# Column maxima read from PSUM, the first weight splits in the dispatch stage, and the combine stage begun ahead of the last expert

**Profiler page.** The page is one execution under the profiler, slowest core; times in us unless marked ns, Lnnn a source line. Parts: engine busy times, 40 slices in busy tenths (PEclk is TensorE's granted clock), DMA queues, the critical chain, the costliest instruction groups (busy, mean ns, idle before and its releaser), DMA issues.

```text
span 593.4 us, 11881 instructions
## 1 busy us (share of the span) xinstructions
PE 548.5 (92%) x3880; PEld 506.5 (85%) x3880; DVE 472.6 (80%) x1338; ACT 393.6 (66%) x1054; POOL 322.2 (54%) x327
## 2 busy tenths in 40 slices
PE   6889999999999999999898997999779999969998
PEld 3778999999999899999786766899658788869998
DVE  5788878788888879896859996877798999965553
ACT  3876969696887859596834536477476667555552
POOL 7363754444554554533549879774088999810000
PEclk9899999999999999999999998999889999989999
DMA  8602000000110000000003332050077888614552
GB/s 212 201 2 72 2 2 2 1 2 1 34 58 2 2 2 2 1 2 2 2 20 158 150 134 108 20 199 1 2 276 256 285 281 267 231 35 147 177 176 71
DMA packets 35372, 53.36 MB, mean 90 GB/s; under 512 B 6157, under 2 KB 21457, under 8 KB 35313
## 3 DMA queue, kind: packets, MB, share of 16 engines
q1 hardware_dynamic: 35313, 52.61, 26.5%
HBM read 42.12 MB, written 10.49 MB: 89 GB/s over the span
## 4 chain that ended last, share of the span: by engine, by line
PE 59%; DVE 19%; POOL 8%; ACT 6%; issue 6%; DMA 1%; SPq 0%; DVEq 0%; POOLq 0%; ACTq 0%
PE ps L1458 8%; PE ps L1326 8%; PE ps L1387 8%; DVE w_gu_low L876 7%; PE ps L1277 6%; PE ps L1258 5%; PE ps L1310 5%; PE ps L1358 4%; PE ps L1289 3%; PE ps L1312 2%; POOL prob L599 2%; PE ps L1447 2%; DVE eo_high L1139 2%; ACT expo L730 2%; DVE hid L1126 1%
## 5 line engine op out<-in xcount | busy, mean ns | idle before, releaser
L599 POOL TENSOR_TENSOR prob<-expo,prec 128x512 f32<-128x512 f32 x64 | 66.9, 1045 | 97.3 <-DVE prec L992 96.1
L730 ACT ACTIVATE expo<-expo,nmin 128x154 f32<-128x154 f32 x256 | 106.2, 423 | 4.1 <-DVE nmin L981 3.6
L981 DVE CUSTOM_DVE_ANT_0 expo<-ps,maskb 128x154 f32<-128x154 f32 x256 | 69.2, 313 | 11.8 <-PE ps L1277 11.4
L660 POOL TENSOR_TENSOR wkq_low<-w_raw,wkq_high 128x1024 fp32r<-128x1024 f32 x16 | 51.3, 3209 | 27.5 <-ACT wkq_high L688 27.5
L1277 PE MATMUL ps<-kbd,qT_high 128*128 128x308 f32 x256 | 61.2, 323 | 0.3 <-ACT qT_high L669 0.3
L1001 DVE TENSOR_TENSOR pT_low<-ps,pT_high 128x512 fp32r<-128x512 f32 (+1 forms) x96 | 57.4, 598 | 4.2 <-ACT pT_high L744 3.8
L744 ACT CAST pT_high<-ps 128x512 fp32r<-128x512 f32 (+1 forms) x96 | 49.1, 515 | 15.5 <-PE ps L1289 11.8
L669 ACT ACTIVATE oT_high<-ps,bv_c 128x256 fp32r<-128x256 f32 x64 | 29.9, 468 | 36.8 <-PE ps L1312 36.8
L730 ACT ACTIVATION_READ_ACCUMULATOR expo<-expo,nmin 128x1 f32 x256 | 50.2, 196 | 0.0
L876 DVE TENSOR_TENSOR w_gu_low<-w_raw,w_gu_high 128x1024 fp32r<-128x1024 f32 x18 | 46.9, 2616 | 1.2 <-ACT w_gu_high L688 1.2
L1277 PEld LDWEIGHTS ps<-kbd,qT_high 128*128 128x128 f32 x256 | 40.1, 191 | 0.8 <-issue 0.5
(11 more groups left out here) (215 smaller groups left out, 1806.8 us busy)
## 6 DMA issues: line engine op xcount, KB each, us to landing
logits_dram<-lsb SPq DMA_DIRECT2D x16, 512.0 KB, 2.6
w_raw<-in_L_ffn_Wg_dram SPq DMA_DIRECT2D x16, 512.0 KB, 3.9
w_raw<-in_L_ffn_Wu_dram SPq DMA_DIRECT2D x16, 512.0 KB, 4.5
w_raw<-in_L_ffn_Wd_dram SPq DMA_DIRECT2D x16, 512.0 KB, 4.3
lraw<-logits_dram SPq DMA_DIRECT2D x16, 512.0 KB, 3.7
out_dram<-outb SPq DMA_DIRECT2D x16, 128.0 KB, 1.7
x<-in_x_dram SPq DMA_DIRECT2D x1, 1792.0 KB, 12.8
wk_raw<-in_L_xattn_Wk_dram SPq DMA_DIRECT2D x2, 512.0 KB, 5.0
```

The source lines that it names most:

```text
L599: pool.tensor_tensor(prob[:, n % 2, :, heads, :], expo[:, n % 2, pp, :, :, 0:P], prec[:, n % 2, pp].unsqueeze(3).to_broadcast([P, 2, 2, P] ...
L660: pool.tensor_tensor(low, w_raw[:, i % RAW].rearrange("p (k n) -> p k n", k=KD if w == 0 else FT), high, ALU.subtract).then_inc(gate_low i ...
L730: ins = act.activation(row, row, ACT.Exp, scale=-1.0, bias=nmin[:, n % 2, pp, j, h:h + 1], accum_out=psums[:, n % 2, pp, j, h:h + 1])
L981: ins = dve.tensor_tensor_reduce(out=expo[:, n % 2, pp, j, h, :], in0=ps[:, s % NS, h * SK:(h + 1) * SK], in1=maskb[:, (2 * (n // QUADS) + ...
```

**Old kernel.**

| what | before |
|---|---|
| median of 3 runs (lowest, highest) | 595.6 us (593.63, 595.86) |
| profiled execution, its span | 595.16 us, 593.4 us |
| busy over the span: PE, DVE, ACT, POOL | 548.5, 472.6, 393.6, 322.2 us |
| logits, 320 to 330 us: PE, DVE, ACT, POOL busy; granted clock | 9.99, 9.80, 5.48, 9.76 us; 1.00 |
| dispatch, 400 to 415 us: the same | 15.00, 11.25, 11.18, 6.96 us; 1.00 |
| end of the dispatch, 415 to 430 us | 10.73, 11.15, 6.88, 0.00 us; 0.82 |
| first experts, 430 to 445 us | 11.92, 14.94, 11.47, 13.10 us; 0.84 |
| experts, 475 to 480 us | 4.73, 4.92, 3.21, 5.00 us; 1.00 |
| first combine tiles, 530 to 540 us | 9.03, 4.59, 2.63, 0.00 us; 0.83 |
| combine, 560 to 575 us | 15.00, 7.77, 8.88, 0.00 us; 1.00 |

**Computes.**

```python
def expert_layer(x):                       # after the attention layer; x: 2 x 1024 x 256
    x = layernorm(x, norm_g, norm_b)
    se = layernorm(slot_embeds, slot_g, slot_b) * scale            # 16 experts x 64 slots x 256
    logits = einsum("bnd,esd->bnes", x, se)
    dispatch = softmax(logits, axis=1)                             # over the 1024 tokens: column maxima
    combine = softmax(logits.reshape(b, n, 1024), axis=-1)         # over the 1024 slots: row maxima
    slots = einsum("bnd,bnes->besd", x, dispatch)
    gate = gelu(einsum("besd,edf->besf", slots, Wg) + bg)          # Wg, Wu: 16 x 256 x 512
    up = einsum("besd,edf->besf", slots, Wu) + bu
    eout = einsum("besf,efo->beso", gate * up, Wd) + bd            # Wd: 16 x 512 x 256
    return einsum("bns,bso->bno", combine, eout.reshape(b, 1024, 256))

x = x + cross_attention(layernorm(x), ctx, ctx, mask)              # 16 heads of 64, 154 keys
x = x + expert_layer(layernorm(x))
```

**Modification.**

- The column maxima are taken from PSUM in two halves of 512 columns, as are ScalarE's copies; a PSUM bank is free for the tile after next once its maximum is taken.
- The splits of the first two experts' weights and the bias row are events of the last dispatch steps (W, B), and the first expert's GU stands right behind the last sT. Splits of weights that lie where the tokens' halves are wait for the dispatch product that reads them last.
- The first three combine tiles are made from lsb in place in dispatch steps 9 to 11 instead of from a load after the experts.
- At the end both transposes of combine tile 0 and 7 of its 8 parts (COa) precede what needs the last expert; the last expert's down weights go into a buffer of the gate weights.
- The product that adds a bias row reads its selector as a broadcast column instead of a stored 128-column matrix.
- Buffers move to make room (weights where the tokens' halves were, one buffer for gate and output), and the shifts of the engines' orders are set anew.

```diff
-SLOTS_HEAD = [('H', 0), ('MX', 1, 0), ('H', 1), ('D', 0), ('MX', 1, 1), ('MB', 1, 0)]
-LATER_SLOTS_ACT = {('E', 0): 4, ('E', 1): 4, ('E', 2): 7}
-LATER_SLOTS_DVE = {'L': 1, 'A': 4}
-LATER_SLOTS_POOL = {'E': 1.5}
-LATER_EXPERTS_ACT = {'C': 2}
-LATER_EXPERTS_DVE = {'HT': -2, 'GU': -1}
+FIRST_LOW_DVE = ((0, 2), (1, 0))
+FIRST_AT = {9: [('C', 0)], 10: [('C', 1)], 11: [('C', 2)], 12: [('W', 0, 0)], 13: [('B', 0), ('W', 0, 1)], 14: [('W', 0, 2), ('B', 1), ('W', 1, 2)]}
+SLOTS_TAIL = [
+    ("sT", 15), ("GU", 0), ("W", 1, 0), ("W", 1, 1),
+]
+EXPERTS_TAIL = [
+    ("HT", 14), ("EO", 13), ("CT", 0, 0), ("HT", 15), ("CT", 0, 1), ("EO", 14), ("EO", 15), ("COa", 0),
+]
+SLOTS_HEAD = [
+    ("H", 0), ("MX", 1, 0), ("H", 1), ("D", 0), ("MX", 1, 1), ("MB", 1, 0),
+]
+LOGITS_AT = {8: [('MX', 0, 0)], 10: [('MB', 0, 0), ('MX', 0, 1)], 12: [('MB', 0, 1)], 13: [('E', 0)], 14: [('E', 1)], 15: [('E', 2)]}
+LATER_SLOTS_ACT = {
+    "GU": 3.5, ("E", 0): 4, ("E", 1): 4, ("E", 2): 7, "sT": 2,
+}
+LATER_SLOTS_DVE = {
+    "GU": 3.5, "L": 1, "A": 4, "E": 1, ("C", 2): 0.5,
+}
+LATER_SLOTS_POOL = {
+    "E": 1.5, ("C", 0): 1, ("L", 14): -4, ("L", 13): 0.5, "L": 0.5, ("C", 1): 2, ("E", 8): 3.5,
+}
+LATER_EXPERTS_ACT = {
+    "C": 2, ("EO", 14): -0.5,
+}
+LATER_EXPERTS_DVE = {
+    "HT": -2, "GU": -1, "C": -0.5,
+}
...
-        logits += {TB: [("MX", 0, 0)], TB + 2: [("MB", 0, 0), ("MX", 0, 1)], TB + 4: [("MB", 0, 1)],
-                   TB + 5: [("E", 0)], TB + 6: [("E", 1)], TB + 7: [("E", 2)]}.get(i, [])
+        logits += LOGITS_AT.get(i, [])
     slots = list(SLOTS_HEAD)
     for n in range(B * ST):
         slots += [("H", n + 2)] * (n + 2 < B * ST) + [("E", n + 3)] * (n + 3 < B * ST) + [("D", n + 1)] * (n + 1 < B * ST)
         slots += [("A", TILES - A_LATE + n)] * (n < A_LATE)
-        slots += [("MB", 1, 1)] * (n == 0) + [("sT", n)]
-    experts = [("GU", 0)]
-    for e in range(E):
-        experts += [("GU", e + 1)] * (e + 1 < E) + [("HT", e)] + [("EO", e - 1)] * (e >= 1)
-    experts.remove(("EO", E - 2))
-    experts.remove(("HT", E - 1))
-    experts += [("C", 0), ("C", 1), ("HT", E - 1), ("EO", E - 2), ("CT", 0, 0), ("CT", 0, 1), ("EO", E - 1)]
-
-    pieces = [(e, w) for e in range(2) for w in range(3)]
-    for kind, e, *_ in experts:
+        slots += [("MB", 1, 1)] * (n == 0) + [("sT", n)] * (n + 1 < B * ST) + FIRST_AT.get(n, [])
+    slots += SLOTS_TAIL
+    experts = []
+    for e in range(E - 2):
+        experts += [("GU", e + 1), ("HT", e)] + [("EO", e - 1)] * (e >= 1)
+    experts += [("GU", E - 1)] + EXPERTS_TAIL
+
+    pieces = [ev[1:] for ev in slots if ev[0] == "W"]
+    assert sorted(pieces) == [(e, w) for e in range(2) for w in range(3)]
+    for kind, e, *_ in [("GU", 0)] + experts:
         if e + 2 < E and kind == "GU":
             pieces += [(e + 2, 0), (e + 2, 1)]
-        elif e + 2 < E and kind == "EO":
+        elif kind == "GU" and e + 2 == E:
+            pieces += [(E - 1, 2)]
+        elif e + 3 < E and kind == "EO":
             pieces += [(e + 2, 2)]
     piece_no = {piece: i for i, piece in enumerate(pieces)}
...
     combine = []
     for i in range(TILES):
-        combine += [("CT", i + 1, 0), ("CT", i + 1, 1)] * (i + 1 < TILES) + [("C", i + 2)] * (i + 2 < TILES)
+        combine += [("CT", i + 1, 0), ("CT", i + 1, 1)] * (i + 1 < TILES) + [("C", i + 2)] * (1 <= i < TILES - 2)
         combine += [("CO", i)]
 
...
+    x2, x2_at = [], []
+    for half in ("high", "low"):
+        x2_at.append(-(-nc.sbuf_base // 32) * 32)
+        x2.append(sb(lg, "x2_" + half, [P, TILES, DN], F32R))
+    colmax_at = -(-nc.sbuf_base // 32) * 32
     colmax = sb(lg, "colmax", [P, B, ES])
+    nb_b = sb(lg, "nb_b", [P, B, ES])
     den = sb(lg, "den", [P, 2])
-    nb_b = sb(lg, "nb_b", [P, B, ES])
...
+    lraw = sb(ex, "lraw", [P, 3, ES])
+    raw_at = -(-nc.sbuf_base // 32) * 32
     w_raw = sb(ex, "w_raw", [P, RAW, 1024])
     BW = 2 * F + D
-    b_raw = sb(ex, "b_raw", [E, BW])
+    b_row = sb(ex, "b_row", [P, BW], F32R)
     gate = sb(ex, "gate", [P, F])
-    eo = halves(ex, "eo", [P, B, ST, D])
-    w_gu = halves(ex, "w_gu", [P, 2, 2, KD, F])
-    hT = halves(ex, "hT", [P, 2, FT, P])
-    lraw = sb(ex, "lraw", [P, 3, ES])
-    outb = sb(ex, "outb", [P, 2, D])
+    outb = gate[:].rearrange("p (s d) -> p s d", s=2)
+    eo = [sb(ex, "eo_high", [P, B, ST, D], F32R)]
+
+    w_gu = [nc.alloc_sbuf_tensor_at("w_gu_" + half, [P, 2, 2, KD, F], F32R, offset=at)
+            for half, at in zip(("high", "low"), x2_at)]
+
+    b_raw = nc.alloc_sbuf_tensor_at("b_raw", [E, BW], F32, offset=colmax_at + 4 * ES)
+    sb(ex, "under_weights", [P, (colmax_at - nc.sbuf_base) // 4])
+    eo.append(sb(ex, "eo_low", [P, B, ST, D], F32R))
     ex.close()
     w_d = [w[:, :, :].rearrange("p r (f d) -> p r f d", f=FT) for w in wkq]
-    b_pick = small("b_pick", 0, 0, [P, E, P], F32R)
-    b_row = small("b_row", 1, 0, [P, BW], F32R)
-    hid = small("hid", 1, BW, [P, 2, F])
-    cb = ExitStack()
-
-    combT = halves(cb, "combT", [P, 2, ST, P])
-    cb.close()
+    b_pick = small("b_pick", 0, 2 * TB * P, [P, E], F32R)
+    hid = small("hid", 0, 0, [P, 2, F])
+    hT = [small("hT_high", 1, 0, [P, 2, FT, P], F32R), small("hT_low", 1, 2 * F, [P, 2, FT, P], F32R)]
+
+    comb = nc.alloc_sbuf_tensor_at("comb", [P, 2, 2, ST, P], F32R, offset=raw_at)
+    combT = [comb[:, :, h] for h in range(2)]
...
 
     def weight_piece(e, w):
 
+        if (e, w) == (E - 1, 2):
+
+            return [w_gu[s][:, E % 2, 0].rearrange("p k n -> p (k n)").rearrange("p (f d) -> p f d", f=FT)
+                    for s in range(2)]
         return [(w_gu[s][:, e % 2, w] if w < 2 else w_d[s][:, e % 2]) for s in range(2)]
...
         for i, (e, w) in enumerate(pieces):
+            if i == RAW - 1:
+
+                sp.wait_ge(d_shift, B * ST)
+                sp.wait_ge(amax_ready, TB + 1)
...
+            elif ev[0] == "W" and ev[1:] not in FIRST_LOW_DVE:
+                weight_low(ev[1], ev[2])
+
+        def weight_low(e, w):
+
             i = piece_no[e, w]
             pool.wait_ge(w_high, i + 1)
             high, low = weight_piece(e, w)
             pool.tensor_tensor(low, w_raw[:, i % RAW].rearrange("p (k n) -> p k n", k=KD if w == 0 else FT), high,
-                               ALU.subtract).then_inc(gate_low if w == 0 else down_low, 1)
+                               ALU.subtract).then_inc(low_made(e, w)[0], 1)
+
+        for ev in order_pool + later(logits + slots, LATER_SLOTS_POOL):
+            step(ev)
+        for e, w in pieces[6:]:
+            if w != 1:
+                weight_low(e, w)
 
 
...
             act.wait_ge(d_raw[i % RAW], 16 * (i // RAW + 1))
             if e >= 2:
 
-                act.wait_ge(gu_full, e - 1) if w < 2 else wait_done(act, ("EO", e - 2))
+                act.wait_ge(gu_full, e - (w < 2)) if w < 2 or e == E - 1 else wait_done(act, ("EO", e - 2))
+            else:
+
+                wait_done(act, ("D", (B * ST - 3 if w == 2 else ST - 1) if e == 0 else B * ST - (2 if w == 2 else 1)))
             act.copy(weight_piece(e, w)[0],
...
             elif ev[0] == "L":
                 i = ev[1]
                 act.wait_ge(l_full, i + 1)
-                act.copy(lsb[:, i].rearrange("p (c n) -> p c n", c=2), ps[:, 2 * (i % 2):2 * (i % 2) + 2, :])\
-                    .then_inc(l_ready, 1)
+                for c in range(2):
+                    act.copy(lsb[:, i, c * 512:(c + 1) * 512], ps[:, 2 * (i % 2) + c, :]).then_inc(l_ready, 1)
...
+            elif ev[0] == "W":
+                weights_high(ev[1], ev[2])
+            elif ev == ("B", 1):
+                act.wait_ge(d_bias, 48)
+                act.wait_ge(const_dve, 3)
+                act.copy(b_row[0:E], b_raw[:]).then_inc(b_high, 1)
...
+                elif e + 2 == E:
+                    weights_high(E - 1, 2)
...
             elif ev[0] == "C":
                 i = ev[1]
-                act.wait_ge(d_lld[i % 3], 16 * (i // 3 + 1))
-                act.activation(lraw[:, i % 3], lraw[:, i % 3], ACT.Exp, bias=neg_amax[:, i:i + 1],
+                if i < 3:
+
+                    act.wait_ge(amax_ready, i + 1)
+                    act.wait_ge(d_shift, ST)
+                    act.wait_ge(d_lst, 16 * TILES)
+                else:
+                    act.wait_ge(d_lld[i % 3], 16 * (i // 3))
+                act.activation(lraw[:, i % 3], lsb[:, i] if i < 3 else lraw[:, i % 3], ACT.Exp, bias=neg_amax[:, i:i + 1],
                                accum_out=csum[:, i:i + 1]).then_inc(c_ready, 1)
...
-        wait_done(act, ("D", B * ST - 1))
-        act.wait_ge(d_lst, 16 * TILES)
-        weights_high(0, 0)
-        weights_high(0, 1)
-        act.wait_ge(d_bias, 48)
-        act.wait_ge(const_dve, 3)
-        act.copy(b_row[0:E], b_raw[:]).then_inc(b_high, 1)
-        for e, w in pieces[2:6]:
-            weights_high(e, w)
...
             elif ev[0] == "L":
                 i = ev[1]
-                dve.wait_ge(l_ready, i + 1)
-
                 b = i // TB
```

(134 more changed lines are left out.)

**After the run.**

| | before | after |
|---|---|---|
| median | 595.49 us (4 runs, 593.63 to 595.86) | 576.77 us (4 runs, 575.81 to 578.19) |
| profiled execution, its span | 595.16 us, 593.4 us | 577.03 us, 575.3 us |

A forecast was written before the change was run, and what follows sets the result against it. TensorE was taken as busy nearly throughout, so only the waits between its work could be won. The terms summed as 595.6 - 10 - 5 - 1 + 1 = 580.6 us; predicted 580.5 us, range 575.5 to 587.5.

The forecast's parts named there:

- I put down nothing: Logits stage, where VectorE is full: two half-width column maxima should cost as much as one; no gain or loss.
- where it had about 1: Wait for column maxima ahead of the second batch's transposes (3.8 us): about 1 us won, the maximum no longer following the whole copy.
- The first experts, 10 us: Last dispatch transpose to fourth gate/up group: 12 us of waits and lower clock; early splits save 10 us.
- 2 us of waits: Same stretch: about 2 us remain, as second and third experts' gate/up pieces still wait.
- The lower clock: Behind the waits for weight splits after the dispatch: counted with them in the 12 us beyond TensorE's work.
- The end, 5 us: Last experts and first combine products: ready tiles and seven of eight parts early remove most waits, 5 us saved.
- The dispatch, 1 us lost to ScalarE's new work: Dispatch: ScalarE, with 3.8 us spare in 15, gets three exponents and four splits; about 1 us lost.
- The way to the other side: Logits stage: PSUM banks held until VectorE reads; 16 tiles slip 1.2 us each, 19 lost, about 600 us; slower chance 0.03.

**Why the prediction was right on the whole and wrong in three of its terms.**

The forecast was 580.5 us against 595.6, 15 us less; the kernel went from 595.49 to 576.77 us, 18.7 less. The direction and the range held; the terms did not all hold.

**Main cause.** VectorE and GpSimd no longer hold each other up in the logits stage, the first experts' weight splits run during the dispatch, and the first combine tile is worked on while the last expert's output is not there yet. In the trace they are 4.8, 6.65 and 6.7 us, with 0.8 us at the start of the dispatch, less 1.0 us in the combine: 18.1 us. The runs that had one part alone or left one out come to the same, as an estimate: the PSUM source alone gave 4.8 us in the logits and 1.1 in the dispatch; from logits tile 1 to the last product the kernel after lost 4.3 us without the early splits, 2.3 without the early exponents and 3.3 without the early part of the first combine product; and the small bias selector can account for 2.1: about 18 us together.

**The logits stage, "I put down nothing": the failed step.** The reasoning was that two half-width column maxima cost VectorE as much as one of full width. They nearly do, 2 x 685 ns against 1323 ns. What it left out is the other engine. The full-width maximum had two operands in SBUF, and GpSimd's addition of the norm's shift took 1240 ns on average beside it and 738 ns once one operand came from PSUM. From 320 to 330 us GpSimd had been busy 9.76 of 10 us, as full as VectorE, and was busy 6.92 after. TensorE's wait for this addition fell from 1.6 to 0.8 us, its waits of 0.9 and 1.1 us for the low halves of x shrank to 0.3, and logits tiles followed each other every 3.0 us in place of 3.05 to 3.2. With this part alone put into the kernel before, the transposes of the second batch's maxima started at 360.96 us, the same as with the whole change (360.98), against 365.81. Of these 4.8 us 3.7 lie ahead of the end of the last logits product, where the forecast had nothing, and 1.2 behind it, where it had about 1. On the whole time this part alone took 4.7 us off by the medians (590.44 against 595.15 us). With the maxima read from SBUF in the kernel after, the time was 591.12 us, 14.3 more. The Trainium skill, SBUF — State Buffer, section "Who interferes with whom", says that a VectorE instruction with two SBUF inputs contends with a GpSimd instruction that reads SBUF, and one with at most one SBUF input, outside the modes that use both ports, does not. By that rule the forecast should have had a gain here, and the traces agree in both directions: VectorE's half-width maximum took 1098 ns from SBUF and 685 ns from PSUM, while its row maximum, with one SBUF input, took 1207 ns before and 1213 after.

**The first experts, 10 us: too large.** The stretch from the last dispatch transposes to the fourth gate/up group became 6.65 us shorter. That splits behind the dispatch held TensorE up was right; how much of the stretch would go was not. The estimate left 2 us of waits; the trace has 4.1 us (1.67 for VectorE's split of expert 1's gate weights, 0.58 and 0.75 for GpSimd's splits, 1.08 for the low half of the hidden values), and about 1 us more, as the pair ahead of a wait and the pair behind it no longer overlap. Another engine was full each time: VectorE was busy for 19.9 of 20 us here before, and GpSimd for all of 420 to 430 us after. The lower clock, which the forecast counted among what would be won, did not set the length, as far as the runs show: with the PSUM source alone it was 0.83 over these 20 us in place of 0.75, and the stretch took the same 24.3 us. With the first splits put back behind the dispatch the kernel took 581.87 us and the stretch 22.2 us, so being early is worth 4.6 us; the small bias selector, a write of 0.11 us on VectorE in place of 2.23, can account for the other 2.1 but was not run alone. After, VectorE's split took 2.89 us where another one, with GpSimd idle, took 1.22. Moving one of GpSimd's splits away put another in its place: VectorE's took 3.28 us, and the time stayed where it was (575.91 us).

**The end, 5 us: the mechanism right, the size a little small.** The waits of 1.76 us for the exponent and 2.75 us for the last expert and the slow products behind them went away, 6.7 us in all, of which the combine gives 1.0 back. About 0.6 us of that stand ahead of tile 1's products, because the three products that are left of tile 0 are too few to cover VectorE's writing of tile 1's low half, which ended at 517.46 us with the products starting at 517.57. Another 0.3 stand ahead of tile 4's transposes, whose exponent on ScalarE waited 1.01 us for its load from DRAM. With the first three exponents put back behind the experts the kernel took 579.27 us; without the early part of the first combine product, 21 of its 24 matmuls, 578.81 us.

**The dispatch, 1 us lost to ScalarE's new work: the wrong sign.** The dispatch became 0.8 us shorter, from 57.12 to 56.28 us. The new work costs 0.3 us (55.98 us with the PSUM source alone), and it is the exponents: with them put back behind the experts the dispatch took 55.86 us, with the splits put back 56.24. Against that stand the 1.1 us that the PSUM source alone gives there, which the forecast did not have. What they consist of was not separated. It is not the clock alone: in the 5 us behind the wait for the maxima the granted clock was 0.67 before, 0.74 after and 1.00 with the PSUM source alone, and yet the last two kernels had reached the same point of the dispatch by 375.3 us.

**The way to the other side**, PSUM banks held up by a full VectorE and a time of 600 us, did not come: no logits tile waited for a bank, and tiles came closer together. VectorE was as full as before (10.00 us of the 10 from 320 to 330, 9.80 before), but the maximum stood right behind ScalarE's copy: a tile whose last product ended at 352.5 us had its maxima by 354.5, and its banks were next written at 355.3.

That the sum came close is in part luck. By the trace the logits with their tail gave 3.8 us more than forecast, the dispatch 1.8 and the end 0.7, and the first experts 3.35 less: 18.1 us in place of 15.

**What to carry to other kernels.**

When a VectorE operation's operand moves between SBUF and PSUM, price what it does to GpSimd beside it, and not only its own duration: compare the neighbour's mean time in stretches with and without it. At the seam of two stages an early start wins only up to the next engine that is full: list what VectorE and GpSimd have to do in the first 10 us behind the seam before TensorE's waits are counted as gone. A wait on TensorE can cost more than its length where the clock falls behind it and TensorE sets the pace (3.3 us for a wait of 2.0 without the early part of the first combine product); behind the dispatch, where VectorE was full, a clock of 0.75 in place of 0.83 cost nothing.

**What the runs showed of the hardware.**

- A VectorE subtraction of 128x1024 with both inputs in SBUF took 1.22 us with GpSimd idle and 2.7 us on average beside GpSimd's splits in the expert loop; GpSimd's own took 2.4 us on average in one place of the loop and 3.4 us in the other, beside VectorE's. Cut into two halves, such an operation can be held up twice: reading from SBUF beside GpSimd's subtractions, the two halves of one column maximum took 1.70 and 2.83 us, 4.46 together, and 1.29 together from PSUM; uncut it had taken 1.23 to 2.06 us at this place.
- The granted clock behind a wait is not settled by the wait's length. Before, PE waited 2.75 us for the last expert and ran eight products in 2.05 us, with a granted clock of 0.66 from 530 to 535 us. With the PSUM source alone it waited 2.73 us at the same place and ran them in 1.19 us, at 1.00 from 525 to 530 us. That is 1.3 us from the product's start to the next transposes (4.26 and 2.95 us); whether it is also what spreads this kernel's runs from 587.4 to 592.0 us was not shown. The same at the start of the dispatch: behind waits of 2.67 us after and 2.69 with the PSUM source alone, the granted clock from 360 to 365 us was 0.74 and 1.00. The timeline with the PSUM source alone, at the last expert:

```profile
524.90 1.19 PE L1462 MATMUL ps<-eo_high,combT_high 128*128 128x256 f32 x8 [2.73 <-DVE eo_low L1146]
```
